# Routed experts after four transformer sequences: the row scatter moved behind the round's end, block tables and padding made inside the rounds, expert block copies moved from GpSimd to VectorE

## The diff under test

- The 16 scatters of a round are no longer issued at its end. They are issued by GpSimd in the odd steps of the next round's stage A (in the first round all slots point past the table, so that nothing is written), and for the last round at the beginning of the expert blocks, where the loads of rows wait for all 16. The buffer of rows is moved so that stage A does not write over it.
- The block tables (16 VectorE operations) are made in every round behind the last stream's gates, and the 8 padding stores are issued by SyncE in every round ahead of the two stores of x. The round ends when padding and x stores have landed.
- In the expert blocks VectorE, instead of GpSimd, copies the second weights and the scatter targets; ScalarE, instead of VectorE, writes the transposed rows with the layer norm's weight and bias. GpSimd only issues scatters.
- At the start VectorE and GpSimd each clear a wider area (4,416 columns).

```diff
@@ initial block, VectorE and GpSimd @@
+                v.memset(streams[0].values_rows, 0.0)
                 for st in streams:
-                    for values in (st.vnat, st.vmix):
-                        v.memset(values[:, :, LHEADS * (LHD + 1):], 0.0)
+                    v.memset(st.slots[:], SPARE)
...
+            @block.gpsimd
+            def _(pool):
+                nc.gpsimd.memset(streams[1].values_rows, 0.0)
...
+        def scatter_rows(st, i, t):
+            nc.gpsimd.indirect_dma_start(rows_dram, bass.IndirectOffsetOnAxis(st.slots[:, i, t:t + 1], 0), st.rows[:, i, t, :], None,
+                                         bounds_check=SPARE - 1, oob_is_err=False).then_inc(scattered, 16)
+
+        def block_tables(dve, link):
+            v.tensor_scalar(numbers[:], taken[:], -1.0, None, ALU.add).then_inc(tables_ready, 1)
...
+            v.tensor_scalar(experts[:], expert, float(EXPERTS - 1), None, ALU.min).then_inc(tables_ready, 1)
...
+            v.tensor_scalar(starts[:], start, float(SPARE), None, ALU.min).then_inc(tables_ready, 1)
@@ expert blocks, SyncE @@
-                sp.dma_start(rows_dram[SPARE:SPARE + P, :], nothing[:]).then_inc(padded, 16)
-                sp.wait_ge(pads_ready, 1)
-                for e in range(EXPERTS):
-                    row = nc.sync.value_load(numbers[0:1, e:e + 1], min_val=0, max_val=SPARE - P)
-                    sp.dma_start(rows_dram[bass.ds(row, P), :], nothing[:]).then_inc(padded, 16)
                 sp.dma_start(whole, per_partition(part_dram.rearrange("b n d -> (b n) d"))).then_inc(whole_in, 16)
-                sp.wait_ge(blocks_ready, 2)
-                sp.wait_ge(padded, 16 * (EXPERTS + 1))
+                sp.wait_ge(scattered, 16 * STREAMS * TOP * TILES)
@@ expert blocks, ScalarE @@
-                for b in range(BLOCKS):
+                for i in range(BLOCKS + 2):
+                    if i < BLOCKS:
+                        act.wait_ge(rows_turned, i + 1)
+                        if i >= 2:
+                            act.wait_ge(hidden_made, i - 1)
+                        nc.scalar.activation(xT[:, i % 2, :], turned[i % 2][:, 0:P], ACT.Identity, bias=w("ln2b"), scale=w("ln2w")
+                                             ).then_inc(inputs_ready, 1)
+                    b = i - 2
+                    if b < 0:
+                        continue
@@ expert blocks, VectorE @@
-                (the block tables)
                 for i in range(BLOCKS + 4):
                     if i < BLOCKS:
...
                         v.tensor_copy(w1[:, i % 2, :], up[:, bass.ds(e, 1), :].rearrange("p a n -> p (a n)")).then_inc(up_ready, 1)
-                        dve.wait_ge(rows_turned, i + 1)
-                        v.tensor_scalar(xT[:, i % 2, :], turned[i % 2][:, 0:P], w("ln2w"), w("ln2b"), ALU.mult, ALU.add).then_inc(inputs_ready, 1)
+                        if i >= 3:
+                            dve.wait_ge(results_made, i - 2)
+                        v.tensor_copy(w2[:, i % 3, :], down[:, bass.ds(e, 1), :].rearrange("p a n -> p (a n)")).then_inc(down_ready, 1)
+                        dve.wait_ge(rows_in[i % AHEAD], 16 * (i // AHEAD + 1))
+                        if i >= AHEAD:
+                            dve.wait_ge(results_out[(i - AHEAD) % 3], 16 * ((i - AHEAD) // 3 + 1))
+                        v.tensor_copy(targets[:, i % AHEAD:i % AHEAD + 1], rows[:, i % AHEAD, P + 1:ROW]).then_inc(targets_ready, 1)
                     b = i - 4
                     if 0 <= b < BLOCKS:
                         dve.wait_ge(results_made, b + 1)
+                        dve.wait_ge(targets_ready, b + 1)
                         if b >= 3:
                             dve.wait_ge(results_out[b % 3], 16 * (b // 3))
                         v.tensor_scalar(result[:, b % 3, :], made[b % 2][:, 0:P], rows[:, b % AHEAD, P:P + 1], None, ALU.mult
@@ expert blocks, GpSimd @@
-                (the copies of w2 and targets, and the scatter of results, for every block)
+                for st in streams:
+                    for t in range(TILES):
+                        for i in range(TOP):
+                            scatter_rows(st, i, t)
+                for b in range(BLOCKS):
+                    pool.wait_ge(results_ready, b + 1)
+                    g.indirect_dma_start(routed_dram, ...)
@@ rounds, VectorE, behind the gates @@
                         v.tensor_reduce(st.rows[:, :, :, P], st.mine, X_AXIS, ALU.add).then_inc(st.row_gates.sem, 1)
+                        if st.index == STREAMS - 1:
+                            block_tables(dve, link)
@@ rounds, GpSimd, stage A and the end of stage D @@
                         for i in range(NA + 5):
                             if 4 <= i <= NA and i % 4 == 0:
                                 widen("A", (i - 1) // 4)
+                            if last_stage == "D" and i < NA and i % 2 == 1:
+                                scatter_rows(st, i // 2 % TOP, i // 4)
                             yield ("A", i)
...
+                        if last_stage == "D":
+                            pool.wait_ge(scattered, 16 * STREAMS * TOP * TILES)
                         rsqrt("B")
...
-                        pool.wait_ge(*st.row_gates.done("D"))
-                        for t in range(TILES):
-                            for i in range(TOP):
-                                g.indirect_dma_start(rows_dram, bass.IndirectOffsetOnAxis(st.slots[:, i, t:t + 1], 0), st.rows[:, i, t, :], None,
-                                                     bounds_check=SPARE - 1, oob_is_err=False).then_inc(scattered, 16)
                         if st.index == STREAMS - 1:
-                            pool.wait_ge(scattered, 16 * STREAMS * TOP * TILES)
                             g.tensor_scalar(token[:], token[:], float(STREAMS * SEQ), None, ALU.add)
@@ rounds, SyncE, end of stage D @@
                         sp.wait_ge(*streams[0].M.filled("D wo"))
+                        sp.dma_start(rows_dram[SPARE:SPARE + P, :], nothing[:]).then_inc(padded, 16)
                         sp.dma_start(down, down_dram.rearrange("p (e n) -> p e n", e=EXPERTS)).then_inc(down_in, 16)
+                        sp.wait_ge(tables_ready, 1)
+                        for e in range(EXPERTS):
+                            row = nc.sync.value_load(numbers[0:1, e:e + 1], min_val=0, max_val=SPARE - P)
+                            sp.dma_start(rows_dram[bass.ds(row, P), :], nothing[:]).then_inc(padded, 16)
                     (the two stores of x, as before)
                     if last_stage == "D":
+                        sp.wait_ge(padded, 16 * (EXPERTS + 1))
+                        sp.wait_ge(tables_ready, 3)
```

More of the change, by code:

```diff
@@ L34 @@
 AHEAD = 6
-DOWN_AT = 6144
+ROWS_AT = 5760
+DOWN_AT = 6944
+TABLES_AT = 7040
 TOPK = 6
@@ L205, in __init__ @@
         self.vmix = part(kz + qz + vz, TILES, VW)
+        self.values_rows = part(kz + qz, 2 * vz)
         n = LHEADS * (LHD + 1)
@@ L223, in __init__ @@
         self.top = sb("top" + s, [HEADS, 24])
-        self.rows = part(0, TOP, TILES, ROW)
-        at = TOP * TILES * ROW
+        self.rows = part(ROWS_AT, TOP, TILES, ROW)
+        at = ROWS_AT + TOP * TILES * ROW
         self.offs = part(at, TILES, EXPERTS)
@@ L305, in __init__ @@
         self.mask_in = sem("mask_in" + s)
-        self.x_out = sem("x_out" + s)
 REGION = LHEADS * (WIN + SEQ) + PAIRS * SEQ + 2 * TILES * VW
@@ L364, in program @@
         up_in = sem("up_in")
+        x_out = sem("x_out")
         down_in = sem("down_in")
         scattered = sem("scattered")
+        padded, tables_ready = (sem(n) for n in ("padded", "tables_ready"))
         layer_in = [sem(f"layer_in{l}") for l in range(LAYERS)]
@@ L369, in program @@
         causal_in = sem("causal_in")
-        rotary_in = sem("rotary_in")
-        autocorrelation_in = sem("autocorrelation_in")
+        rotary_autocorrelation_in = sem("rotary_autocorrelation_in")
         rotary_made = sem("rotary_made")
@@ L432, in _, with pieces @@
                 v.tensor_copy(nothing[:, P + 1:ROW], c("nowhere"))
+            @block.gpsimd
+            def _(pool):
+                nc.gpsimd.memset(streams[1].values_rows, 0.0)
+        def pieces(flat, at, *shapes):
+            parts = []
+            for a, n in shapes:
+                parts.append(flat[:, at:at + a * n].rearrange("p (a b) -> p a b", a=a))
+                at += a * n
+            return parts
+        def scatter_rows(st, i, t):
+            nc.gpsimd.indirect_dma_start(rows_dram, bass.IndirectOffsetOnAxis(st.slots[:, i, t:t + 1], 0), st.rows[:, i, t, :], None,
+                                         bounds_check=SPARE - 1, oob_is_err=False).then_inc(scattered, 16)
@@ new lines, in block_tables @@
+        def block_tables(dve, link):
+            v = nc.vector
+            exists, past, used, small, wide = pieces(streams[1].region, TABLES_AT, (EXPERTS, TOKENS // P), (BLOCKS, EXPERTS), (BLOCKS, EXPERTS),
```

(52 more changed lines are left out.)

## What the kernel has to compute

```python
# x: (4, 512, 128); all float32
x = x + cross_attention(layernorm(x), ctx, mask)        # stage A
x = x + local_attention_ffn(layernorm(x))               # stage B, two layers
x = x + autocorrelation(layernorm(x), ctx)              # stage C
x = x + L1_ffn(layernorm(x))                            # stage D, cut below

def L1_ffn(x):
    nx = layernorm(x, ln1_w, ln1_b)
    x = x + causal_attention(nx, Wqkv, bqkv, Wo, bo)
    nx2 = layernorm(x, ln2_w, ln2_b)
    topk_vals, topk_idx = top_k(nx2 @ gate_W, 2)        # of 8 experts
    gate_w = softmax(topk_vals)
    dense_gates = sum(one_hot(topk_idx, 8) * gate_w[..., None], axis=-2)
    moe_out = 0
    for e in range(8):
        h = gelu(nx2 @ fc1_w[e].T + fc1_b[e])           # 128 -> 512
        moe_out += (h @ fc2_w[e].T + fc2_b[e]) * dense_gates[..., e:e + 1]
    return x + moe_out
```

## Baseline

| what | value |
|---|---|
| median of 3 runs | 1368.32 us (1366.28 to 1368.96) |
| profiled execution, its own time | 1369.92 us |
| its span | 1368.2 us, mean granted TensorE clock 0.871 |
| PE / DVE / ACT / POOL busy over the span | 1032.3 / 771.0 / 517.0 / 444.4 us |
| VectorE at the start | clears 1,024 columns in 0.91 us, is done with clears at about 3.9 us, waits 2.10 us for the constants until 6.02 us; SyncE's first load of x is issued at 7.42 us |
| end of round one | first scatter starts at 598.22 us, the last lands and lets GpSimd go on at 620.46 us, next round's first x load is issued at 624.60 us |
| end of round two | VectorE has the slots and gates of the last stream at 1222.00 us and the last residual sum at 1225.41 us |
| expert blocks | first load of rows issued at 1257.15 us, first TensorE transpose at 1260.44 us, last result scaled at about 1348.95 us |
| TensorE, 1261 to 1350 us | busy 78.2 of 89 us at a granted clock of 0.98 |
| DVE / POOL busy, 1261 to 1350 us | 39.5 / 64.0 us |

### Profiler output for the unedited kernel

One profiled execution on the slowest core, in us unless ns is written; L12 is line 12 of the kernel. 1 busy time (PEld: TensorE's weight loads), 2 busy tenths in 40 slices (PEclk: granted clock), 3 DMA queues, 4 the chain that ended last, 5 costly groups with the idle time before them and its releaser, 6 DMA issues. The chain is left out here.

```text
span 1368.2 us, 22565 instructions
## 1 busy us (share of the span) xinstructions
PE 1032.3 (75%) x7903; PEld 653.5 (48%) x7903; DVE 771.0 (56%) x2293; ACT 517.0 (38%) x1443; POOL 444.4 (32%) x607
## 2 busy tenths in 40 slices
PE   4886888698777879933886878788876879951884
PEld 2553565367444433431653556356543423341884
DVE  6877843882544691353877853683454692262443
ACT  2643653455311006501752563465211105610452
POOL 4006511650312003355005521650231103442774
PEclk9998999998987888955998999998988798965998
DMA  5001000210001000024000100300001000022123
GB/s 195 2 2 26 22 10 8 86 25 2 18 0 62 1 0 1 7 96 171 1 2 16 33 9 1 93 17 10 11 8 62 1 1 1 2 93 75 51 54 118
DMA packets 25154, 47.59 MB, mean 35 GB/s; under 512 B 6205, under 2 KB 16449, under 8 KB 23632
## 3 DMA queue, kind: packets, MB, share of 16 engines
q1 hardware_dynamic: 22768, 41.89, 9.8%
q0 software_dynamic: 2272, 4.24, 1.0%
HBM read 31.72 MB, written 7.38 MB: 29 GB/s over the span
## 5 line engine op out<-in xcount | busy, mean ns | idle before, releaser
L637 PE MATMUL ps<-place,hT 128*128 128x512 f32 x224 | 125.6, 689 | 26.6 <-DVE normal L1349 24.6
L1632 POOL TENSOR_SCALAR small<-mv 128x4 f32<-128x4 f32 x32 | 7.3, 228 | 339.9 <-DVE mv L1228 339.9
L1679 POOL TENSOR_TENSOR rn<-rn,mhalf 128x8 f32<-128x8 f32 x64 | 112.0, 1750 | 5.3
L1034 ACT ACTIVATE probs<-probs,nm 128x77 f32<-128x77 f32 x256 | 88.5, 347 | 60.1 <-DVE nm L1320 59.7
L628 PE MATMUL ps<-cs,probs 128*77 128x128 f32 (+1 forms) x512 | 81.1, 296 | 30.0 <-ACT probs L1062 19.4
L1516 DVE TENSOR_REDUCE region<-ps 128x2 f32<-128x768 f32 (+3 forms) x88 | 92.0, 1121 | 11.8 <-PE ps L913 11.8
L628 PEld LDWEIGHTS ps<-cs,probs 128*77 128x77 f32 (+1 forms) x512 | 66.3, 157 | 57.6 <-ACT probs L1062 24.5
L1183 ACT ACTIVATE probs<-ps 128x1024 f32<-128x1024 f32 (+3 forms) x44 | 28.4, 706 | 141.3 <-PE ps L936 141.3
L637 PEld LDWEIGHTS ps<-place,hT 128*128 128x128 f32 x224 | 43.2, 216 | 79.9 <-DVE normal L1349 44.7
L1528 DVE COPY region<-ps 64x512 f32<-64x512 f32 x32 | 22.0, 688 | 97.4 <-PE ps L949 96.9
L936 PE MATMUL ps<-region 32*128 32x128 f32 (+3 forms) x512 | 74.6, 521 | 2.8 <-DVE region L1518 2.8
(11 more groups left out here) (266 smaller groups left out, 2445.9 us busy)
## 6 DMA issues: line engine op xcount, KB each, us to landing
region<-region SPq DMA_DIRECT2D x56, 130.0 KB, 2.3
place<-weights SPq DMA_DIRECT2D x4, 1668.0 KB, 11.3
region<-down_in SPq DMA_DIRECT2D x2, 2064.0 KB, 7.7
place<-constants SPq DMA_DIRECT2D x2, 2048.0 KB, 7.7
place<-up_in SPq DMA_DIRECT2D x2, 2048.0 KB, 7.9
region<-rows SPq DMA_DIRECT2D x39, 65.0 KB, 1.8
region<-routed SPq DMA_DIRECT2D x8, 256.0 KB, 5.0
wt<-weights SPq DMA_DIRECT2D x2, 640.0 KB, 6.2
```

The source lines that it names most:

```text
L637: last = nc.tensor.matmul(bank[0:rows, 0:cols], lhsT, rhs, start=(i == 0), stop=(i == len(terms) - 1))
L1034: last = nc.scalar.activation(row, row, ACT.Exp, bias=st.nm[:, i % 2, n:n + 1], accum_out=st.sums_of[:, t % 2, 4 * g + n:4 * g + n + 1])
L1679: g.tensor_tensor(rn, rn, mhalf[:, 0:8], ALU.pow).then_inc(st.norms.sem, 1)
```

## Expected

The prediction took the round ends, where only GpSimd's scatters hold the barrier, and the expert blocks, a loop of latencies, to matter. Terms -8.6 + 0 + 1.3 + 13 gave about +5.7 us: 1374 us, range 1361 to 1383.

## On the chip

Change in run time: +1.1%.

The changed kernel took 1380.93 us (median of 4 runs, 1378.62 to 1388.36) against 1367.66 us before (median of 4): ratio 1.0106, 95% interval 1.0073 to 1.0140 (the quotient of the two medians is 1.0097, inside the interval; a fifth run of the changed kernel took 1382.17 us). It is slower by about 1%. The forecast was 1374 us, range 1361 to 1383.

The account below looks back on a forecast made before the run.

Parts of the forecast that it names:

- The step on the loop: Expert blocks: VectorE's copy of second weights must wait for the result product, 0.7 us more per block pair, about +13 us.
- The step on the end of round one: End of round one: the round waits for SyncE's padding and x stores instead of GpSimd's scatters, ending 8.6 us sooner.
- The step on the end of round two: Before the expert blocks: the 8.6 us is spent on 16 scatters (20.3 us) ahead of the first load; balance 0.
- The step on the start: Kernel start: the wider clear takes VectorE past the constants' arrival, about +1.3 us.
- ScalarE's room: Expert blocks: ScalarE has the room for the transposed rows; no size given.
- The strongest way to the other side: Expert blocks: GpSimd's copies had slowed VectorE and loads have slack, so the loop keeps its pace: 1361 us.

## Looking back

### Why the prediction was right in direction and short in size

**The main cause.** The changed kernel is slower (1380.93 against 1367.66 us) because VectorE copies a block's second weights ahead of scaling an older block's result, and that copy has to wait until the latest result product has let go of its buffer. VectorE takes its instructions in order, so the scaling waits as well, though its own data are ready; with the scaling waits SyncE's next load of rows, and the loop of 39 blocks is paced by those loads. With the same copy on the same engine, only put behind the scaling, the kernel took 1362.50 us (ratio to before 0.9955, against 1.0106), and its loop 96.1 us instead of 116.5. With the copy left in its place but a fourth buffer, so that it need not wait, it took 1366.35 us (1.0002). So of the price of the copy's place, 1.5% of the time, the wait is about two thirds and the copy's own time about one third. The traces share it out alike: two blocks take 5.09 us where no load of rows lands late in the changed kernel, 4.54 with the fourth buffer and 4.23 with the copy behind the scaling. The wait stands there 36 times in the loop of the changed kernel, 20.7 us together, and not once with the fourth buffer.

That VectorE's queue works in order is stated by the Trainium skill, page "DVE: scalar operands, raw-bit mode, write accounting and state across instructions", section "Flops that outlive an instruction". The traces agree: between 1268 and 1314 us of the changed kernel, 17 steps, the scaling starts 0.4 to 0.6 us behind the start of the waiting copy, never ahead of it.

**The step on the loop was right in mechanism and too small.** It said: the copy must wait for the result product, 0.7 us more for each pair of blocks, +13 us in all. The trace of the changed kernel has exactly that wait (0.47 us idle ahead of the copy, the scaling done 1.65 instead of 1.00 us after the start of the copy of the first weights). But the loop grew by 18.5 us (98.0 to 116.5), and only part of it is this term:

- Where no load of rows lands late, the loads for two blocks went from 4.61 us apart (13 times) to 5.09 us (8 times), less than the 0.7 us forecast. That is 0.5 us, or about 8 us for the 16 pairs between the seventh and the last transpose.
- Some 8 us more lie around loads that land late. On the chain of waits that ended last, four loads of the changed kernel took 3.4 to 3.6 us to land instead of the usual 1.8, against one such (3.60 us) before. What they took beyond 1.8 us is 6.8 against 1.8 us, so 5 us. Behind some of them TensorE ran at a granted clock below full (0.94 over the stretches 1310 to 1338 and 1338 to 1366 us, against 1.00 in the loop before), with products of 1.5 us instead of 0.9. The forecast had no term for this.
- 2.2 us arise while the pipeline fills, up to the seventh transpose. There ScalarE loads its GELU table (1.28 us) behind its first transposed rows and with TensorE waiting, where the kernel before had loaded it some 6 us ahead of its first load of rows. The forecast had no term for this either. This table load stands on the chain in all five kernels in which ScalarE writes the transposed rows, in neither of the two others.
- 0.6 us arise behind the last transpose.

The loads' time of landing is as before in the median (1.8 us). Late ones stand on the chain of every kernel here; four or five in the two with the changed loop, one to three in the others. Whether the changed loop makes them more frequent or only puts more of them on the chain, and why they land late, was not tested. So the late landings stay an open part of the 18.5 us; the slower undisturbed pace does not hang on them, and the kernel before with only the loop's new division of work shows it again (5.11 us).

**The step on the end of round one was right.** It said that the barrier would be let go by SyncE's padding and stores instead of GpSimd's scatters, 8.6 us sooner. Measured from the last layer norm's statistics to the next load of x: 41.0 us before, 32.7 after, a gain of 8.3 us, and the same 32.7 us in all five kernels with this code. GpSimd had room for the scatters in the next round's first stage, as the step also said: the changed kernel began the second round 8.3 us ahead and was 9.7 us ahead at the end of that stage.

**The step on the end of round two was a little too kind.** It said that what the earlier barrier gives, the scatters ahead of the first load take back, for a balance of zero at the first transpose. The 16 scatters took what was forecast, 20.3 us (1234.07 to 1254.35 us), but SyncE's padding began 0.9 us after the slots were known instead of at once, and the first load was issued at 1256.49 us, 2.1 us after the end of the last scatter, for its landing. The stretch from the last layer norm's statistics grew by 2.5 us up to the first load and by about 1.1 us up to the first transpose, since the first load now lands in about 1.9 us instead of 3.2.

**The step on the start was right in kind.** It said +1.3 us for the wider clear. VectorE's clear of 4,416 columns took 3.74 us and the first load of x came 1.84 us later (9.26 against 7.42 us). The Trainium skill, page "VectorE: DVE Perf Modes", section "Zero memsets can be issued as uint32 (trn2)", says that a clear takes one cycle for each element whatever the type. With the 0.96 GHz that the same page of the Trainium skill has for VectorE, that is an estimate of 4.6 us for 4,416 columns. The trace does not bear it out: it has 0.85 ns a column here and 0.89 in the narrower clear of before (1,024 columns in 0.91 us), less than the 1.04 ns of one such cycle, and the measurement decides.

**ScalarE's room was judged rightly, and the gain in it was missed.** The prediction said that ScalarE has room for the transposed rows. With GpSimd's copies put back but the transposed rows left on ScalarE the kernel took 1360.85 us; with the transposed rows on VectorE as before too, 1368.59 us. So one operation of 0.4 us taken off VectorE's path ahead of the scaling is worth 7.7 us in the medians (intervals 0.9924 to 0.9965 and 0.9964 to 1.0015 of the time before). In the traces two blocks take 4.31 instead of 4.53 us where no load lands late. The changed kernel has this gain and loses it, and more, to the copy.

**The strongest way to the other side did not come.** It said that the loop might keep its pace, for 1361 us, because GpSimd's copies had slowed VectorE and the loads had slack. Neither reason is in the traces: VectorE's copy of the first weights takes 0.43 us in the median with GpSimd's copies beside it and without them, and the loads had no slack before either, as TensorE waited for them at every second transpose. The time of about 1361 us is reached once the copy stands behind the scaling or is back on GpSimd (1362.50 and 1360.85 us).

**The sum.** Forecast -8.6 + 0 + 1.3 + 13 = +5.7 us. By the traces' stretches it is -8.3 (end of round one) + 2.5 (head) + 1.8 (start) + 18.5 (loop) + 0.6 (tail) = +15.1 us, against 13.3 us between the medians; the rest is within the spread of the rounds' bodies, which is several microseconds for the same code. The term that was mis-sized most is the loop, 13 us forecast and 18.5 measured; the head, put at 0, measured 2.5. That 1380.93 us still lies inside the stated range, near its upper end, owes more to the width of the range than to the sum.

The rounds' part of the change alone (loop as before) took 1368.59 us, ratio 0.9989 with an interval that holds 1: the 8.3 us gained at the end of round one are given back in part at the start (1.8) and in the head (2.4). In that trace the rest went into a loop of the same code that was 3.7 us longer (its chain has three loads of rows that took 3.4 to 3.6 us to land, against one before; why they did was not tested). The interval, 0.9964 to 1.0015, holds the 4 us that would be left without that.

### What to carry to other kernels

Where loads are released by the last operation of an engine's loop step, put every copy that only fills a buffer for later behind that operation, above all a copy that has to wait; an engine with half its time free (VectorE was busy 45 of 103 us in the changed loop) still loses the time if the order is wrong. Before moving an instruction to another engine, list what each of its waits waits for, and see which of the operations behind it would be free to go: one more buffer takes the wait away, another place takes the duration away as well. A gain at a barrier counts only for what is not then put in front of the next stage: here 16 scatters cost nothing that shows in the next round's first stage, and cost 20 us of open time where there was no next round. Look also at what an engine did in idle time: giving ScalarE work ahead of its first GELU put a table load of 1.28 us onto the chain that had been hidden.

### What the runs showed that was not expected

- The price hangs on the place of one instruction of 0.43 us: 116.5 us of loop with it ahead of the scaling, 96.1 us behind it.
- With only that instruction moved, the changed kernel is faster than the one before (1362.50 us, ratio 0.9955).
- An operation of 0.4 us taken off VectorE's path to ScalarE, which then does it ahead of its four GELUs, makes the kernel 7.7 us faster (1368.59 to 1360.85 us).
- Rounds with the same code but for the place of the scatters took 574 to 583 us (first) and 577 to 585 us (second) in single profiled executions, with a granted clock between 0.86 and 1.00 in the same stretch of stage B in two of them. A difference below about 8 us in one profiled execution has to be looked for in the stretch where it arises, not in the span.
